# Weights laid out ahead of the launch, and the first microseconds of a local-attention block rearranged

## The edit

The weights and biases arrive as four arrays that numpy has concatenated, reordered and transposed ahead of the launch, and are loaded by four DMAs in place of thirteen. On chip the reordering of Wq and Wk, the turning of the biases, of W1 and of W2, and the copies behind them go. ScalarE's first activations no longer wait for weights. TensorE runs three 128 x 128 matmuls of ones before and six after the two matmuls that build the mask. ScalarE copies all four groups of the first scores out before the values of chunk 1. The waits for all weights move to the first output projection and to the update of W1.

```diff
         def _(sp):
             sp.dma_start(x_sb[:, 0:TILES], x_t[:, 0:TILES]).then_inc(x_in[0], 16)
             sp.dma_start(x_sb[:, TILES:2 * TILES], x_t[:, TILES:2 * TILES]).then_inc(x_in[1], 16)
-            for i, b in ((0, bq), (1, bk)):
-                sp.dma_start(bqk_in[i:i + 1], b.unsqueeze(0)).then_inc(w_first, 16)
-            sp.dma_start(bias_rows[2:3], bv.unsqueeze(0)).then_inc(w_first, 16)
-            sp.dma_start(bias_rows[3:], b1.rearrange("(c p) -> c p", p=P)).then_inc(w_first, 16)
             sp.dma_start(x_sb[:, 2 * TILES:], x_t[:, 2 * TILES:]).then_inc(x_in[2], 16)
-            for dst, src in ((w1[:], W1.rearrange("(c p) d -> p c d", p=P)), (w2[:], W2), (wo[:], Wo),
-                             (bo_row[:], bo.partition_broadcast(P)), (b2_row[:], b2.partition_broadcast(P)),
-                             (scale_c[:], scale.partition_broadcast(P))):
-                sp.dma_start(dst, src).then_inc(w_in, 16)
+            sp.dma_start(rows[:], rows_in.partition_broadcast(P)).then_inc(w_in, 16)
+            sp.dma_start(w_rest[:], w_rest_in).then_inc(w_in, 16)
...
         def _(pe):
+            def spin(n):
+                for _ in range(n):
+                    nc.tensor.matmul(bank_s[3][:, 0:P], ones[:], ones[:], start=True, stop=True)
...
-                    if c == 0:
-                        pe.wait_ge(bias_done, 1)
-                    elif c == 1:
-                        pe.wait_ge(wT_sb, 2)
+                    if c == 1:
+                        pe.wait_ge(QS_done, GH)
...
+                if c == 0:
+                    pe.wait_ge(w_in, 16 * N_W)
                 pe.wait_ge(attT_done, c + 1)
...
+            pe.wait_ge(zeroed, 1)
+            spin(3)
             pe.wait_ge(consts, 4)
...
+            spin(6)
             turn_x(0)
-            pe.wait_ge(w_first, 16 * N_BIAS)
-            pe.wait_ge(bqk_set, 1)
-            nc.tensor.transpose(bank_o[0][:, 0:3 + HC], bias_rows[:], ident[0:3 + HC, 0:3 + HC]).then_inc(bias_ps, 1)
-            pe.wait_ge(w_qkv, 16 * N_QKV)
-            pe.wait_ge(wqk_set, 2)
+            pe.wait_ge(qkv_in, 16)
...
-                if c == -1:
-                    turn_w1()
-                if c == 0:
-                    turn_w2()
...
-            for dst, src in ((wq_in[:], Wq), (wk_in[:], Wk), (wv[:], Wv)):
-                act.dma_start(dst, src).then_inc(w_qkv, 16)
+            act.dma_start(w_qkv[:], w_qkv_in.rearrange("p (a n) -> p a n", a=3)).then_inc(qkv_in, 16)
+            act.dma_start(cols[:], cols_in).then_inc(cols_done, 16)
             act.wait_ge(zeroed, 3)
-            act.wait_ge(w_qkv, 16 * N_QKV)
-            for dst, src in ((wq, wq_in), (wk, wk_in)):
-                ident_act(dst[:].rearrange("p (g d h) -> p g d h", g=NG, d=HD),
-                          src[:].rearrange("p (g h d) -> p g d h", g=NG, h=GH)).then_inc(wqk_set, 1)
...
             copy_xT(0)
-            act.wait_ge(bias_ps, 1)
-            ident_act(bias_cols[:], bank_o[0][:, 0:3 + HC]).then_inc(bias_done, 1)
-            act.wait_ge(bias_done, 1)
+            act.wait_ge(cols_done, 16)
             act.wait_ge(ones_set, 2)
...
+                if c == -1:
+                    copy_scores(0, 2)
+                    copy_scores(0, 3)
                 if c + 2 < NCH:
                     copy_v(c + 2)
-                if scored:
+                if scored and c >= 0:
                     copy_scores(c + 1, 2)
                     copy_scores(c + 1, 3)
...
-                if c == -1:
-                    act.wait_ge(wT_ps, 1)
-                    ident_act(w1T[:], bank_o[1][:]).then_inc(wT_sb, 1)
-                if c == 0:
-                    act.wait_ge(wT_ps, 2)
-                    ident_act(w2T[:].rearrange("p c o -> p (c o)"), bank_o[1][:]).then_inc(wT_sb, 1)
...
             def update_w1():
                 dve.wait_ge(update_ps, 1)
+                dve.wait_ge(w_in, 16 * N_W)
...
-            dve.wait_ge(w_first, 16 * N_BIAS)
-            nc.vector.tensor_copy(bias_rows[0:2].rearrange("p (g d h) -> p g d h", g=NG, d=HD),
-                                  bqk_in[:].rearrange("p (g h d) -> p g d h", g=NG, h=GH)).then_inc(bqk_set, 1)
...
+    laid_out = {
+        "x": given("attn_x"),
+        "w_qkv": _np.concatenate([by_dim(given("attn_Wq")), by_dim(given("attn_Wk")), given("attn_Wv")], axis=1),
+        "w_rest": _np.concatenate([given("attn_Wo"), given("ffn_W1").T,
+                                   given("ffn_W2").T.reshape(HC, P, D).transpose(1, 0, 2).reshape(P, HC * D)], axis=1),
+        "cols": _np.concatenate([by_dim(given("attn_bq"))[None], by_dim(given("attn_bk"))[None], given("attn_bv")[None],
+                                 given("ffn_b1").reshape(HC, P)]).T,
+        "rows": _np.concatenate([given("attn_bo"), given("ffn_b2"), given("ffn_scale").reshape(1)]),
+    }
```

More of the change, by code:

```diff
@@ L28, with block_kernel @@
 FC = FT * P
-def block_kernel(nc, x, Wq, bq, Wk, bk, Wv, bv, Wo, bo, W1, b1, W2, b2, scale, out):
+def block_kernel(nc, x, w_qkv_in, w_rest_in, cols_in, rows_in, out):
     S = x.shape[1]
@@ L54, in block_kernel @@
         x1 = sb("x1", [P, NT, D])
[L55 to L67, removed]
+        w_qkv = sb("w_qkv", [P, 3, D])
+        wq, wk, wv = (w_qkv[:, i] for i in range(3))
+        w_rest = sb("w_rest", [P, D + 2 * HID])
+        wo = w_rest[:, 0:D]
+        w1T = w_rest[:, D:D + HID]
+        w2T = w_rest[:, D + HID:].rearrange("p (c o) -> p c o", o=D)
+        cols = sb("cols", [P, 3 + HC])
+        bqc, bkc, bvc = (cols[:, i:i + 1] for i in range(3))
+        b1c = cols[:, 3:]
+        rows = sb("rows", [P, 2 * D + 1])
+        bo_row, b2_row, scale_c = rows[:, 0:D], rows[:, D:2 * D], rows[:, 2 * D:]
         ident = sb("ident", [P, P])
@@ L116, in block_kernel @@
         x_in = [sem(f"x_in{i}") for i in range(3)]
-        w_first, w_qkv, w_in = sem("w_first"), sem("w_qkv"), sem("w_in")
+        cols_done, qkv_in, w_in = sem("cols_done"), sem("qkv_in"), sem("w_in")
         consts, zeroed = sem("consts"), sem("zeroed")
[L119 to L122, removed]
+        quads_ps, query_set, mask_set, head_set, ones_set, V01_zero, V23_zero = (
+            sem(n) for n in ("quads_ps", "query_set", "mask_set", "head_set", "ones_set", "V01_zero", "V23_zero"))
         dve_ln, var1_done, rstd1_done, xn_done = (sem(n) for n in ("dve_ln", "var1_done", "rstd1_done", "xn_done"))
@@ L142, in block_kernel @@
         stored = [sem("stored0"), sem("stored1")]
-        N_BIAS, N_QKV, N_W = 4, 3, 6
+        N_W = 2
         LAST = NCH - 1
@@ L211, in add_bo @@
                 nc.gpsimd.tensor_tensor(x_bo[:, t0:t1], x_sb[:, t0:t1],
-                                        bo_row[:].unsqueeze(1).to_broadcast([P, t1 - t0, D]),
+                                        bo_row.unsqueeze(1).to_broadcast([P, t1 - t0, D]),
                                         ALU.add).then_inc(x_bo_done, 1)
@@ L233, in add_b2 @@
                 nc.gpsimd.tensor_tensor(x_bo[:, i0:i1], x1[:, i0:i1],
-                                        b2_row[:].unsqueeze(1).to_broadcast([P, FT, D]),
+                                        b2_row.unsqueeze(1).to_broadcast([P, FT, D]),
                                         ALU.add).then_inc(x1b_done, 1)
@@ L307, in project @@
                     pe.wait_ge(even_done, 1)
-                q = nc.tensor.matmul((bank_o[1] if c == 0 else bank_p)[:, 0:CHUNK], wq[:], xT[c % 2][:],
+                q = nc.tensor.matmul((bank_o[1] if c == 0 else bank_p)[:, 0:CHUNK], wq, xT[c % 2][:],
                                      start=True, stop=True)
@@ L311, in project @@
                     q.then_inc(q0_ps, 1)
-                nc.tensor.matmul(bank_p[:, CHUNK:], wk[:], xT[c % 2][:], start=True, stop=True).then_inc(qk_ps, 1)
+                nc.tensor.matmul(bank_p[:, CHUNK:], wk, xT[c % 2][:], start=True, stop=True).then_inc(qk_ps, 1)
             def project_v(c):
@@ L321, in project_v @@
                             xT[c % 2][:, j * WIN:(j + 1) * WIN],
-                            wv[:].rearrange("p (g h d) -> p h g d", g=NG, h=GH)[:, h], start=True, stop=True)
+                            wv.rearrange("p (g h d) -> p h g d", g=NG, h=GH)[:, h], start=True, stop=True)
                 mm.then_inc(v_ps, 1)
@@ L384, in out_proj @@
                     mm = nc.tensor.matmul(bank_o[c % 2][:, CHUNK + t * P:CHUNK + (t + 1) * P],
-                                          attT[:, t * P:(t + 1) * P], wo[:], start=True, stop=True)
+                                          attT[:, t * P:(t + 1) * P], wo, start=True, stop=True)
                 mm.then_inc(wo_ps, 1)
[L388 to L399, removed]
             def turn_x2(f):
@@ L717, in update_w1 @@
                 dve.wait_ge(update_ps, 1)
-                nc.vector.scalar_tensor_tensor(w1T[:], bank_t[:], scale_c[:], w1T[:], ALU.mult,
+                dve.wait_ge(w_in, 16 * N_W)
+                nc.vector.scalar_tensor_tensor(w1T, bank_t[:], scale_c, w1T, ALU.mult,
```

(24 more changed lines are left out.)

## What the kernel has to compute

```python
x = x + attn(layernorm(x))
    q, k, v = x @ Wq + bq, x @ Wk + bk, x @ Wv + bv       # 128 x 128 each
    allowed = (j <= i) & (i - j < 32)
    out = softmax(where(allowed, q k^T / sqrt(8), -1e30)) v @ Wo + bo
x = x + ffn(layernorm(x))
    h = gelu(x W1^T + scale * x m1^T + b1)                # W1 512 x 128, m1 512 x 128 from tokens 1..16
    y = h W2^T + scale * h m2^T + b2                      # W2 128 x 512
```

## The kernel as it stood

| | before |
|---|---|
| median of the timed runs | 126.68 us |
| profiled execution, its own time | 124.16 us |
| profiled execution, span of the trace | 122.3 us |
| busy: PE / DVE / ACT / POOL | 94.9 / 77.7 / 69.3 / 66.4 us |
| chain that ended last: PE / DVE / ACT / POOL / issue | 52% / 17% / 10% / 8% / 8% |
| DMA traffic | 15,094 packets, 5.46 MB |

### Profiler output for the unedited kernel

The page is one execution under the profiler, slowest core; times in us unless marked ns, Lnnn a source line. Parts: engine busy times, 40 slices in busy tenths (PEclk is TensorE's granted clock), DMA queues, the critical chain, the costliest instruction groups (busy, mean ns, idle before and its releaser), DMA issues.

```text
span 122.3 us, 5470 instructions
## 1 busy us (share of the span) xinstructions
PE 94.9 (78%) x2365; PEld 74.0 (61%) x2365; DVE 77.7 (64%) x202; ACT 69.3 (57%) x137; POOL 66.4 (54%) x80
## 2 busy tenths in 40 slices
PE   1029894799795749987879987667989958999990
PEld 0016762788674638876668775553474944876990
DVE  2815659488879585978979879979860058320031
ACT  0591294397883558768579896974093904408000
POOL 7860353939563935919999469997097006000000
PEclk9999999756999965799999999999999999999999
DMA  3691103112131021121121022000000000302022
GB/s 89 199 320 37 35 20 59 37 24 44 37 50 38 17 32 40 32 39 40 28 43 44 13 38 52 23 5 0 0 5 0 0 0 0 90 1 86 0 89 82
DMA packets 15094, 5.46 MB, mean 45 GB/s; under 512 B 8535, under 2 KB 14942, under 8 KB 15070
## 3 DMA queue, kind: packets, MB, share of 16 engines
q1 hardware_dynamic: 14638, 4.92, 16.7%
q10 hardware_dynamic: 432, 0.20, 0.6%
HBM read 1.97 MB, written 1.05 MB: 25 GB/s over the span
## 4 chain that ended last, share of the span: by engine, by line
PE 52%; DVE 17%; ACT 10%; POOL 8%; issue 8%; DMA 2%; ACTq 1%; DVEq 0%
PE bank_s L441 12%; POOL sraw L207 7%; PE bank_o L367 6%; PE bank_p L455 6%; PE bank_o L384 5%; PE bank_s L344 5%; PE bank_t L455 4%; DVE probsT L669 4%; DVE rowmax L663 4%; PE bank_t L319 3%; ACT sraw L523 2%; DMA wv<-in_L_attn_Wv_dram 2%; PE bank_o L376 2%; ACT V L523 2%; POOL rstd L202 2%
## 5 line engine op out<-in xcount | busy, mean ns | idle before, releaser
L207 POOL TENSOR_TENSOR sraw<-sraw,rowmax 128x512 f32<-128x512 f32 x32 | 32.6, 1044 | 14.9 <-DVE rowmax L663 14.8
L555 ACT ACTIVATE probs<-sraw 128x512 f32<-128x512 f32 x32 | 19.9, 639 | 12.2 <-POOL sraw L207 12.2
L669 DVE STREAM_TRANSPOSE probsT<-probs 128x512 f32<-128x512 f32 x32 | 20.9, 687 | 4.3 <-ACT probs L555 4.2
L663 DVE TENSOR_REDUCE rowmax<-sraw 128x8 f32<-128x512 f32 x32 | 20.4, 678 | 3.3 <-ACT sraw L523 3.3
L523 ACT ACTIVATE sraw<-bank_s 128x512 f32<-128x512 f32 x32 | 17.4, 604 | 4.9 <-PE bank_s L344 4.8
L344 PE MATMUL bank_s<-KT,QS 32*128 32x64 f32 x512 | 17.2, 279 | 3.3 <-DMA QS<-qT 1.9
L344 PEld LDWEIGHTS bank_s<-KT,QS 32*128 32x128 f32 x512 | 17.0, 196 | 4.1 <-DMA QS<-qT 2.2
L441 PE MATMUL bank_s<-x2T,w1T 128*128 128x512 f32 x32 | 14.6, 600 | 3.4 <-DVE x2T L714 1.8
L573 ACT ACTIVATE hidden<-bank_s,bias_cols 128x512 f32<-128x512 f32 x16 | 10.3, 689 | 9.8 <-PE bank_s L441 9.6
L367 PE MATMUL bank_o<-V,probsT 128*32 128x36 f32 x1016 | 13.2, 214 | 2.1 <-issue 2.0
L367 PEld LDWEIGHTS bank_o<-V,probsT 128*32 128x32 f32 x1016 | 11.9, 122 | 4.0 <-issue 3.5
(11 more groups left out here) (96 smaller groups left out, 145.4 us busy)
## 6 DMA issues: line engine op xcount, KB each, us to landing
V<-v_sb SPq DMA_DIRECT2D x32, 36.0 KB, 2.3
QS<-qT SPq DMA_DIRECT2D x28, 32.0 KB, 2.0
x_sb<-in_L_attn_x_dram SPq DMA_DIRECT2D x1, 768.0 KB, 5.1
out_dram<-y SPq DMA_DIRECT2D x3, 256.0 KB, 2.2
w<-in_L_ffn_W_dram SPq DMA_DIRECT2D x2, 256.0 KB, 5.4
x_sb<-in_L_attn_x_dram SPq DMA_DIRECT2D x2, 128.0 KB, 2.7
out_dram<-y SPq DMA_DIRECT2D x2, 128.0 KB, 1.8
wq_in<-in_L_attn_Wq_dram ACTq DMA_DIRECT2D x1, 64.0 KB, 2.2
```

What stands on the lines that cost most here:

```text
L207: nc.gpsimd.tensor_tensor(sraw[g][:], sraw[g][:], rowmax[g][:].unsqueeze(2).to_broadcast([P, BLOCKS, 2 * WIN]), ALU.subtract).then_inc(cen ...
L555: nc.scalar.activation(probs[g][:], sraw[g][:].rearrange("p j k -> p (j k)"), ACT.Exp, scale=float(HD) ** -0.5).then_inc(probs_done, 1)
L663: nc.vector.tensor_reduce(rowmax[g][:], sraw[g][:], AX.X, ALU.max).then_inc(max_done, 1)
L669: nc.vector.transpose(probsT[u % 8][:].rearrange("p j q -> p (j q)"), probs[g][:]).then_inc(probsT_done, 1)
```

## Measured

Faster: a run takes 4.0% less time than it did.

| | before | after |
|---|---|---|
| median of the timed runs | 127.03 us (10 runs, 125.78 to 133.7) | 124.17 us (11 runs, 120.9 to 127.27) |
| ratio after / before | | 0.9596, interval 0.9514 to 0.9677 |
| profiled execution, its own time / span | 124.16 / 122.3 us | 122.15 / 120.4 us |

The ratio sets only the fast runs of each kernel against one another, those within 1.5% of its fastest (three of the eleven after, seven of the ten before), and the medians hold all runs, which is why the medians are only 2.3% apart. The changed kernel is faster, by 4.0% in the ratio.

The account below looks back on a forecast made before the run. One long chain through the chunks sets the end, with ScalarE bounding the head. Terms 1.9 + 0.75 + 0.45 - 0.1, near 3.0 to 3.4 us of 126.68, gave 123.4 us, 8 times in 10 between 121.8 and 125.0.

Parts of the forecast that it names:

- The direction and the path: Whole kernel: faster, chance 0.68 (0.29 within 2%, 0.03 slower), through the head and first two chunks of one long chain.
- ScalarE bounds the head, and freeing it brings the copy of the turned x 1.9 us sooner: Head: ScalarE, without reordering and with early table load and zeroing, is free near 5.2; x copied about 1.9 us sooner.
- The first x may land 0.1 to 0.2 us later: Head: first load of x lands 0.1 to 0.2 us later behind the larger weight load; 0.1 us subtracted.
- The clock gives 1.5 us with a chance of one half, so 0.75 us: Head, TensorE: idle matmuls raise the clock, 1.2 us in first projections and some 0.3 in turning x; about one half.
- It may fail because the matmuls end early: Head, TensorE: idle matmuls end near 4.5 but x is turned at 6.0, so the clock gain was given about one half.
- The copy of W1 is worth 0.45 us, that of W2 nothing: ScalarE, before chunk 1: W1's copy takes 0.58 us, about 0.45 on the path; W2's lies beside a busy VectorE.
- Copying all first scores early gives nothing, as the transfer of the next queries takes longer: First scores: copying all early shortens a path that the transfer of the next queries outlasts; no gain counted.
- What the head gains is carried to the end: Whole chain: no chunk waits for outside data once x has landed, so head gains reach the end unless something catches up.
- The way to a slower end: without the weight turns TensorE idles more and stays slow: Two more chunks at low clock, each losing about 1.2 us in projections and as much in scores and values: 127.8 us.

## Afterwards

### Why the prediction was right, and which term was mis-sized

The main cause of the gain is TensorE's clock at the start. The idle matmuls raise it, and ScalarE is now free early enough that TensorE does not lose it before the first projections. The change without its idle matmuls took 0.9828 (0.9702 to 0.9954) of the time before; the kernel before with matmuls that filled TensorE's time up to the projections took 0.9745 (0.9684 to 0.9805). The product is 0.958, and the whole change measured 0.9596: as an estimate, some 2.5% is the clock and 1.7% the rest. By the medians, each against its own runs of before, the two factors are 1.006 and 0.971, the product is 0.977 and the whole change 0.977, which leaves nothing for the rest. So the clock is the larger part either way, and the size of the rest is not shown.

How the early clock reaches the end is not shown trace by trace. Without the idle matmuls the first score copy came 3.67 us later and the traced span was only 2.1 us longer (122.5 against 120.4); with the turning of the weights put back the head was as early and the span 5.4 us longer (125.8). Whether the idle matmuls save time through the first products alone, or also by shifting later stretches of half clock, stays open.

The direction and the path held, and so did the time by the medians: 123.4 us was forecast, 124.17 measured, with a spread of 6.4 us between runs. The forecast gain of 2.6% lies between the 2.3% of the medians and the 4.0% of the ratio. That the sum came out so near is in part luck: in the traced pair (the profiled executions of both kernels) the clock gave more than the half that was counted, ScalarE's early start less than forecast, and 1.6 of the 3.49 us gained by chunk 1 were lost again before the end. By points:

- *ScalarE bounds the head, and freeing it brings the copy of the turned x 1.9 us sooner.* Right in kind: ScalarE is done with its own work at 5.2 us and waits for x. It gave 1.45 us, because x itself landed later.
- *The first x may land 0.1 to 0.2 us later.* Mis-sized: VectorE's first statistics start at 4.20 instead of 3.43, 0.77 us later. With the 192 KB weight load issued behind the first loads of x, which also put the issue of the rest of x back by 0.5 us, they started at 3.34. So the order of the loads made the delay; the weight load that ran beside x is the likelier cause, but the run does not part it from the rest of x. The Trainium skill (DMA: Bandwidth & Descriptors, "Issuing engines are not separate DMA queues") says that transfers started by different engines run on the same 16 DMA engines and interleave; this case agrees: a load that ScalarE's queue started beside x went with a first x that was there 0.86 us later.
- *The clock gives 1.5 us with a chance of one half, so 0.75 us.* This is the term that was mis-sized. The named parts came in full: projections from 3.06 to 1.80 us, the turning of x from 0.69 to 0.44. But the term was priced by the projections and the turning alone, from an execution in which the clock was up by the first scores (1.99 us). Without idle matmuls those scores too took 3.67 us in the trace, and the first score copy started 3.67 us later than in the changed kernel. In time the clock was worth 2.3% to 2.5%, some 3 us. The timed runs of before lie 1.6 to 9.5 us above the traced one; slow first scores in most of them would fit that, but no trace of those runs shows it.
- *It may fail because the matmuls end early.* The doubt was right about the mechanism: with ScalarE's old head put back, TensorE was idle for 1.28 us before the turning of x and for 1.37 us before the projections, these took 3.06 us again, and the median of four runs was 126.06 us; in the kernel before with the nine matmuls, idle for 2.70 us before the projections, they took the same, and the time was no shorter (1.0118 of the time before, 1.0021 to 1.0216). The times put on it were off, to the change's advantage: the matmuls ended at 5.82 us and not near 4.5. So TensorE was idle for only 0.85 and 0.56 us, and the clock held. The Trainium skill (TensorE: Matmul & The Clock Gate, "Part 1: The HAM clock gate (the "warmup" mystery)") puts it as "the default state is throttled, and activity releases the throttle"; the trace agrees, with the 64 small matmuls of the first value projections at 1.08 us in the changed kernel without the idle ones and 0.76 with them.
- *The copy of W1 is worth 0.45 us, that of W2 nothing.* With both turns and copies put back as idle work, the first row maximum of chunk 1 came 0.40 us later, 0.48 us counted from the first score copy, and the time could not be told from the changed kernel's.
- *Copying all first scores early gives nothing, as the transfer of the next queries takes longer.* Missed: the lead grew from 2.73 us at the first score copy to 3.00 us at the row maximum of the last two groups of chunk 0, which waits for those copies, and GpSimd's next subtraction kept it (18.81 instead of 21.81). That is some 0.27 us in the traced pair; no run tried this edit alone.
- *What the head gains is carried to the end.* Only in part, in the traced pair: 3.49 us sooner at chunk 1, 1.85 at the last matmul. The rest went in stretches of half clock that lie elsewhere in each execution, such as 0.64 instead of 0.85 from 28 to 34 us.
- *The way to a slower end: without the weight turns TensorE idles more and stays slow.* A low clock did come in the iteration c = 1, but the traces do not bear out that reason: with the turns put back it was 0.51 from 28 to 40 us, against 0.72 without them. The price was also added up wrong: two chunks at 1.2 us for projections and as much for scores and values, on top of 123.4, make 128.2 us and not 127.8. What sets where the stretches of low clock fall was not tried and stays open.

### What to carry to other kernels

In this kernel idle matmuls at the start paid only where TensorE's work then reached nearly to the first projections: a wait for another engine in between had to be shortened or bridged. Price a clock term from several timed runs and not from one trace, since a single profile can be of a lucky execution. Try issuing what the first step needs ahead of larger loads, even where those are on another queue.

### What the runs showed of the hardware

- The granted clock of a trace's head can mislead. Before, the row from 9.00 to 12.30 us says 1.00 while the 64 value projections took 1.08 us; in the kernel before with nine idle matmuls the same stretch says 0.50 and they took 1.08 us as well. Durations of a repeated shape (1.08 us at 0.50, 0.76 us at 1.00) tell the level, 1.2 or 2.4 GHz.
- Executions of one program differ by more than the change is worth: 120.9 to 127.27 us for the changed kernel. Two traced heads within 0.4 us of one another, of the changed kernel and of the one with the turning of the weights put back, led to spans of 120.4 and 125.8 us, with a granted clock of 0.72 and 0.51 from 28 to 40 us.
